# A six-layer decoder on one core: which engines split B and C of the Mamba phase, and which shifts the first attention pass

## The chip, the cores and the metric

The kernel runs on one core of a Trainium2 chip, as one launch. The metric is the device time of the launch in microseconds (us). The time before is the median of three runs, 3578.6 us (3575.33 to 3594.6).

## What is computed

The reference is a decoder of two layers over 16 sequences of 256 tokens of width 256, each layer with three sublayers and a layer norm behind each. The change touches the first two sublayers, which the kernel works on in one phase: a Mamba block and a cross-attention whose probabilities are a log-softmax.

```python
# Mamba (layer 0), per sequence; 512 inner channels, 16 states
xx, res = split(x @ in_w.T);  xx = silu(conv(xx) + conv_b)
delta, B, C = split(xx_dbl);  delta = softplus(delta @ dt_w.T + dt_b)
carry = exp(delta * A) * carry + delta * B * u        # over 256 tokens
y = sum over states of carry * C;  y = (y + u * D) * silu(res)
x = layernorm(x + y @ out_w.T)
# cross-attention (layer 0), 16 heads of 16
p = log_softmax(where(mask == 0, -1e9, q @ k.T / 4));  x = layernorm(x + (p @ v) @ Wo.T + bo)
```

## The kernel before

The first phase takes about half of the time. It is a software pipeline: every engine runs the same loop `slots()` over iterations `it` from -1 to 18, with 16 slots `n` each, one for each state of the scan. In iteration `it`, the scans are those of sequence `it`; the Mamba preparation (projection, convolution, delta, B, C) is that of the next one, `p = it + 1`; the output projection, layer norm and the projections of the attention are those of `m = it - 1`; the attention itself is that of `a_ = it - 2`; its output and layer norm are those of `e = it - 3`. Each engine works strictly in the order of its program, and semaphores tell it when what it needs is there. So all five kinds of work are present in the 13 iterations from 2 to 14; attention is missing in 0 and 1, and the preparation in 15.

One slot, for state `g = 16 it + n`:
- ScalarE: `dA` of state g + 1, four instructions of 255 tokens (L586).
- GpSimd: `u * B` of state g + 2 into one of three buffers `hs` (L712). It waits for the scan of g (`scanned`) and for TensorE's sum of g - 1 (`summed`).
- VectorE: the scan of g (L487, `tensor_tensor_scan` over 128 x 1024), then the multiply by C (L498), C being read from PSUM.
- TensorE: spreads C of g + 1 over the partitions (L330) and adds the multiplied state g - 1 to y (L337, four matmuls through the identity).
- Attention: in slots 0 to 7 two heads each of the first pass (scores on TensorE L289 and L290, row maxima on VectorE L508, exp and row sums on ScalarE L595); in slots 8 to 15 two heads each of the second pass (scores L298, products with the mask on VectorE L513, values on TensorE L314).

Around the change:
- Shifts. The first pass leaves `nmax` (minus the row maxima) and `sums`. In slot 8 ScalarE takes the logarithm of the sums (L600); VectorE then sets the maxima of fully hidden rows to zero (L559, one `scalar_tensor_tensor`) and subtracts (L562), which gives `nlse`. TensorE turns `nlse` (L470, slot 9), VectorE copies it to `lseT` (L503, slot 10), and TensorE's scores of slot 10 go into the bank that this copy frees.
- Split of B and C. In slot 9 ScalarE copies B, C and the low-rank part of delta to `dbc` (L667). In slot 10 VectorE splits the 32 rows of B and C into three bf16 parts that add up to the fp32 value, rows 0 to 95 of `bc3`: a cast (L566), the rest (L568), its cast `bc_mid` (L570), a copy of that (L572), and what then remains (L573). TensorE uses `bc3` from slot 15 on, through L330.
- Delta. TensorE projects it in slots 10 and 11 into bank `G` (L394), ScalarE takes Abs and Relu of each half (L678, L679), and in slot 12 Exp and Ln of the whole (L683, L685), which needs a load of the function table each way. GpSimd adds and multiplies (L753, L757).
- `neg_v`: in slot 12 TensorE computes it into the same bank `G` (L455), after the Relu of slot 11, and ScalarE copies it out (L641) ahead of the Exp of slot 12.

The semaphore of the split is counted in fours (`bc`), and TensorE waits for the fourth:

```python
pe.wait_ge(S("bc"), 4 * ((g + 1) // NS) + 4)
```

## Time and profile before

| | us |
|---|---|
| median of 3 runs (lowest, highest) | 3578.6 (3575.33, 3594.6) |
| the profiled execution, its own time | 3581.26 |
| span in the profile | 3580.0 |
| busy: TensorE / its weight loads | 2778.1 (78%) / 1920.8 (54%) |
| busy: VectorE | 2414.7 (67%) |
| busy: ScalarE | 1790.6 (50%) |
| busy: GpSimd | 1433.4 (40%) |

PE is TensorE, PEld its weight loads, DVE VectorE, ACT ScalarE, POOL GpSimd, SP the engine that issues the DMAs. Busy time counts every instruction from its start to its end, and so also the time that one which has been issued waits for a port. In the slices of the page VectorE is busy nine tenths of most slices in the first 1700 us, the phase of the change, and less behind it. The trace's timeline gives start, duration, engine, line, operation, output<-inputs, shape, and in brackets how long the engine sat idle before it and what ended that.

### The profile page before, as it was taken

To read this page: it belongs to the slowest core of one execution; us is meant where nothing else is said; L and a number is where in the kernel's file an instruction comes from. 1 tells how busy PE (TensorE), PEld (TensorE's weight loads), DVE (VectorE), ACT (ScalarE), POOL (GpSimd) and SP (SyncE) were. 2 spreads that over 40 slices of the span, in tenths; PEclk is the share of its full clock that TensorE was granted. 3 is DMA by queue.
4 is the path that set the end of the run, shared out by engine and by line. 5 is a ranking of instruction groups with operands and counts; after the bars stand their busy time and mean duration, and the time that the engine had idled before them with its cause. 6 is when DMAs were issued, how large, how long until landed. Compare 5 with 4: busy or idle time off the path is not lost.

```text
span 3580.0 us, 51276 instructions
## 1 busy us (share of the span) xinstructions
PE 2778.1 (78%) x17846; PEld 1920.8 (54%) x17846; DVE 2414.7 (67%) x4090; ACT 1790.6 (50%) x4144; POOL 1433.4 (40%) x943
## 2 busy tenths in 40 slices
PE   4778888888888888877668944788888888738990
PEld 2344455544445555444358933566666666527980
DVE  3999899989989999998476554445455455523336
ACT  3566666656666666665325452244453444423435
POOL 2565555556555555554005552112122121241006
PEclk8789898989889998888669965899999999869995
DMA  2033231233333213332223344333443443334224
GB/s 75 30 65 65 63 67 48 52 62 65 71 62 71 57 43 67 68 56 53 38 79 121 120 144 139 78 85 95 93 101 88 100 98 82 88 107 140 76 70 139
DMA packets 303889, 288.41 MB, mean 81 GB/s; under 512 B 78388, under 2 KB 275140, under 8 KB 300564
## 3 DMA queue, kind: packets, MB, share of 16 engines
q1 hardware_dynamic: 290678, 249.72, 29.0%
q0 software_dynamic: 12960, 35.41, 3.4%
q8 instruction: 150, 2.46, 0.3%
q14 instruction: 101, 0.83, 0.1%
HBM read 197.73 MB, written 87.29 MB: 80 GB/s over the span
## 4 chain that ended last, share of the span: by engine, by line
PE 48%; DVE 28%; issue 6%; ACT 5%; DMA 4%; POOL 3%; SPq 1%; DVEq 0%; POOLq 0%; ACTq 0%
DVE hs L487 9%; PE bank L337 6%; PE bank L183 3%; PE bank L175 3%; DVE nmaxC L508 3%; DVE hs L498 2%; DVE topX L1826 2%; PE bank L1745 2%; PE bank L2201 2%; PE bank L2203 2%; PE bank L2202 2%; PE bank L1639 1%; DVE probsC L513 1%; PE bank L1620 1%; PE bank L377 1%
## 5 line engine op out<-in xcount | busy, mean ns | idle before, releaser
L712 POOL TENSOR_TENSOR hs<-u,b_all 128x1024 f32<-128x1024 f32 x256 | 606.6, 2370 | 547.3 <-DVE hs L487 343.8
L487 DVE TENSOR_TENSOR_SCAN hs<-dA,hs 128x1024 f32<-128x1024 f32 x256 | 678.6, 2651 | 65.1 <-ACT dA L586 43.8
L337 PE MATMUL bank<-hs,ident 128*128 128x512 f32 x1024 | 574.2, 690 | 2.0 <-DVE hs L498 2.0
L586 ACT ACTIVATE dA<-delta,w_A_log 128x255 f32<-128x255 f32 x1024 | 433.7, 505 | 82.3 <-DVE hs L487 81.9
L595 ACT ACTIVATE bank<-bank,nmaxC 128x256 f32<-128x256 f32 x512 | 228.0, 445 | 336.9 <-DVE nmaxC L508 336.6
L498 DVE TENSOR_TENSOR hs<-hs,bank 128x1024 f32<-128x1024 f32 x256 | 312.5, 1221 | 25.4 <-DVE hs L487 0.5
L337 PEld LDWEIGHTS bank<-hs,ident 128*128 128x128 f32 x1024 | 202.8, 220 | 168.8 <-issue 155.1
L330 PE MATMUL bank<-bc,consts 96*128 96x256 bf16 x256 | 77.1, 302 | 165.5 <-DVE hs L498 165.1
L508 DVE TENSOR_REDUCE nmaxC<-bank 128x2 f32<-128x512 f32 x256 | 165.4, 685 | 55.2 <-PE bank L290 55.1
L513 DVE TENSOR_TENSOR probsC<-bank,keepT 128x512 f32<-128x512 f32 x256 | 164.3, 683 | 32.6 <-PE bank L298 32.3
L1826 DVE TENSOR_REDUCE topX<-bank 128x3 f32<-128x384 f32 x256 | 129.9, 551 | 78.6 <-PE bank L1610 78.4
L2410 POOL DMA_INDIRECT w_raw<-sorted_y,y_index x64 | 63.0, 984 | 258.3 <-DMA sorted_y<-y_tile 239.1
L289 PE MATMUL bank<-k_packed,q_packed 96*128 96x256 bf16 x512 | 133.3, 292 | 16.8 <-DMA k_packed<-scratch_q 9.8
L330 PEld LDWEIGHTS bank<-bc,consts 96*128 96x128 bf16 x256 | 25.4, 100 | 223.4 <-DVE hs L498 137.2
L154 POOL TENSOR_TENSOR rstdG<-rstdG,root 128x2 f32<-128x2 f32 x16 | 11.1, 693 | 331.0 <-DVE rstdG L148 331.0
L1942 ACT ACTIVATE probsX<-bank 128x384 f32<-128x384 f32 x256 | 114.3, 505 | 49.9 <-PE bank L1623 49.9
L1620 PE MATMUL bank<-q_packed,k_packed 96*128 96x256 bf16 (+1 forms) x512 | 121.4, 249 | 21.7 <-ACT probsG L1948 17.6
L365 PE MATMUL bank<-xT_in,w_in_w 128*128 128x256 f32 x512 | 123.1, 384 | 16.1 <-DMA w_out_w<-in_out_wT 13.8
L290 PE MATMUL bank<-hide,consts 128*128 128x256 bf16 x512 | 133.1, 291 | 0.0
L1871 DVE TENSOR_TENSOR attG<-attG,sumG 128x512 f32<-128x512 f32 x16 | 11.1, 692 | 178.8 <-ACT sumG L1953 178.8
L298 PEld LDWEIGHTS bank<-q_packed,k_packed 96*128 96x128 bf16 x512 | 53.0, 109 | 140.1 <-issue 70.1
L2001 ACT ACTIVATE q_parts<-q_proj 128x512 bf16<-128x512 f32 x32 | 20.2, 630 | 214.7 <-DVE q_proj L1898 194.2
(457 smaller groups left out, 7736.3 us busy)
## 6 DMA issues: line engine op xcount, KB each, us to landing
b_all<-scratch_b SPq DMA_DIRECT2D x64, 512.0 KB, 3.8
sorted_y<-y_tile SPq DMA_DIRECT2D x141, 128.0 KB, 1.7
scratch_q<-q_parts SPq DMA_DIRECT2D x96, 128.0 KB, 2.0
q_packed<-scratch_q SPq DMA_DIRECT2D x96, 128.0 KB, 4.7
scratch_q<-k_parts SPq DMA_DIRECT2D x96, 128.0 KB, 7.1
k_packed<-scratch_q SPq DMA_DIRECT2D x96, 128.0 KB, 5.1
x_tile<-sorted_x SPq DMA_DIRECT2D x71, 128.0 KB, 2.1
ctxT<-in_ctxT SPq DMA_DIRECT2D x32, 256.0 KB, 6.3
```

Source lines behind the costliest of these rows:

```text
L289: nc.tensor.matmul(dst, q_packed[b % 2][:, h, q * P:(q + 1) * P], k_packed[b % 2][:, h, :], start=True, stop=False)
L290: i = nc.tensor.matmul(dst, identb, hide[b % 2][:, q, :], start=False, stop=True)
L337: i = nc.tensor.matmul(Y[half].t[:, :], ident[:, :], flat(hs[(g - 1) % 3][:, 2 * half:2 * half + 2, :]), start=state == 0, stop=state == N ...
L487: nc.vector.tensor_tensor_scan(flat(h[:, :, :]), flat(dA[g % 2][:, :, :]), flat(h[:, :, :]), 0.0, ALU.mult, ALU.add).then_inc(S("scanned"), 1)
L498: nc.vector.tensor_tensor(h[:, :, :], h[:, :, :], CB[g % 2].t[:, 0:T].unsqueeze(1).broadcast_to([P, DT, T]), ALU.mult).then_inc(S("multipl ...
L508: nc.vector.tensor_reduce(nmax[:, :, j], halves(HB[j % 2].t[:, :]), AX.X, ALU.max, negate=True).then_inc(S("nmax"), 1)
L513: nc.vector.tensor_tensor(probs[(16 * a_ + j) % 7][:, :, :], halves(HB[j % 2].t[:, :]), keepT[a_ % 2][:, :, :], ALU.mult).then_inc(S("prob ...
L586: i = nc.scalar.activation(dA[(g + 1) % 2][:, d, 1:], delta[b % 2][:, d, 1:], ACT.Exp, scale=A[:, d, (g + 1) % NS:(g + 1) % NS + 1])
L595: i = nc.scalar.activation(k.t[:, q * T:(q + 1) * T], k.t[:, q * T:(q + 1) * T], ACT.Exp, bias=nmax[:, q, h:h + 1], accum_out=sums[:, q, h ...
L712: nc.gpsimd.tensor_tensor(hs[(g + 2) % 3][:, :, :], u[b % 2][:, :, :], b_all[:, (g + 2) % 8, :].unsqueeze(1).broadcast_to([P, DT, T]), ALU ...
L1620: nc.tensor.matmul(k.t[:, at:at + n], k_packed[b % 2][:, h, c * P:(c + 1) * P], q_packed[b % 2][:, h, q0:T], start=True, stop=False)
L1826: nc.vector.tensor_reduce(top[s][:, :, at], k.t[:, 0:T + P].rearrange("p (k n) -> p k n", k=3), AX.X, ALU.max, negate=True).then_inc(S("to ...
```

## The change

The split of B and C goes to ScalarE and GpSimd, over slots 10 to 12. ScalarE casts the first part in slot 10; GpSimd subtracts it in slot 11; ScalarE casts the rest twice (to `bc_mid` and to rows 32 to 63); GpSimd subtracts in slot 12, in place; ScalarE casts what remains. VectorE's five instructions of slot 10 go. The shifts go to GpSimd in slot 8, as three instructions with a new tile `shown`: a comparison, a product and a subtraction. VectorE waits for the shifts of the sequence before ahead of its row maxima, and TensorE's wait is counted in threes.

```diff
-                        pe.wait_ge(S("bc"), 4 * ((g + 1) // NS) + 4)
+                        pe.wait_ge(S("bc"), 3 * ((g + 1) // NS) + 3)
...
                                 dve.wait_ge(S("scores1"), 16 * a_ + j + 1)
+                                dve.wait_ge(S("nlse"), 2 * a_)
...
-                    if n == 8 and real(a_):
-                        dve.wait_ge(S("ln_sums"), a_ + 1)
-                        nc.vector.scalar_tensor_tensor(nmax[:, :, :], nmax[:, :, :], -HIDE / 2, nmax[:, :, :], ALU.is_lt,
-                                                       ALU.mult).then_inc(S("nlse"), 1)
-                        dve.wait_ge(S("nlse"), 2 * a_ + 1)
-                        nc.vector.tensor_tensor(nlse[:, :, :], nmax[:, :, :], sums[:, :, :], ALU.subtract).then_inc(S("nlse"), 1)
-                    if n == 10 and real(p):
-                        b3 = bc3[p % 2]
-                        dve.wait_ge(S("low"), p + 1)
-                        nc.vector.tensor_copy(b3[0:32, :], dbc[0:32, :]).then_inc(S("bc"), 1)
-                        dve.wait_ge(S("bc"), 4 * p + 1)
-                        nc.vector.tensor_tensor(bc_rest[:, :], dbc[0:32, :], b3[0:32, :], ALU.subtract).then_inc(S("bc"), 1)
-                        dve.wait_ge(S("bc"), 4 * p + 2)
-                        nc.vector.tensor_copy(bc_mid[:, :], bc_rest[:, :]).then_inc(S("bc_mid"), 1)
-                        dve.wait_ge(S("bc_mid"), p + 1)
-                        nc.vector.tensor_copy(b3[32:64, :], bc_mid[:, :]).then_inc(S("bc"), 1)
-                        nc.vector.tensor_tensor(b3[64:96, :], bc_rest[:, :], bc_mid[:, :], ALU.subtract).then_inc(S("bc"), 1)
...
-                        act.wait_ge(S("bc"), 4 * p)
+                        act.wait_ge(S("bc_rest"), 2 * p)
                         nc.scalar.activation(dbc[:, :], G.t[0:2 * NS + RANK, 0:T], ACT.Copy).then_inc(S("low"), 1)
+                    if n == 10 and real(p):
+                        act.wait_ge(S("low"), p + 1)
+                        nc.scalar.activation(bc3[p % 2][0:32, :], dbc[0:32, :], ACT.Copy).then_inc(S("bc"), 1)
+                    if n == 11 and real(p):
+                        act.wait_ge(S("bc_rest"), 2 * p + 1)
+                        nc.scalar.activation(bc_mid[:, :], bc_rest[:, :], ACT.Copy).then_inc(S("bc_mid"), 1)
+                        nc.scalar.activation(bc3[p % 2][32:64, :], bc_rest[:, :], ACT.Copy).then_inc(S("bc"), 1)
+                    if n == 12 and real(p):
+                        act.wait_ge(S("bc_rest"), 2 * p + 2)
+                        nc.scalar.activation(bc3[p % 2][64:96, :], bc_rest[:, :], ACT.Copy).then_inc(S("bc"), 1)
...
+                    if n == 8 and real(a_):
+                        pool.wait_ge(S("ln_sums"), a_ + 1)
+                        nc.gpsimd.tensor_scalar(shown[:, :, :], nmax[:, :, :], -HIDE / 2, None, ALU.is_lt).then_inc(S("shown"), 1)
+                        pool.wait_ge(S("shown"), a_ + 1)
+                        nc.gpsimd.tensor_tensor(nmax[:, :, :], nmax[:, :, :], shown[:, :, :], ALU.mult).then_inc(S("nlse"), 1)
+                        pool.wait_ge(S("nlse"), 2 * a_ + 1)
+                        nc.gpsimd.tensor_tensor(nlse[:, :, :], nmax[:, :, :], sums[:, :, :], ALU.subtract).then_inc(S("nlse"), 1)
...
+                    if n == 11 and real(p):
+                        pool.wait_ge(S("bc"), 3 * p + 1)
+                        nc.gpsimd.tensor_tensor(bc_rest[:, :], dbc[0:32, :], bc3[p % 2][0:32, :], ALU.subtract).then_inc(S("bc_rest"), 1)
+                    if n == 12 and real(p):
+                        pool.wait_ge(S("bc_mid"), p + 1)
+                        pool.wait_ge(S("bc"), 3 * p + 2)
+                        nc.gpsimd.tensor_tensor(bc_rest[:, :], bc_rest[:, :], bc_mid[:, :], ALU.subtract).then_inc(S("bc_rest"), 1)
```

Where the new instructions stand on their engines, in an iteration with all stages at work (line numbers behind the change are those of the changed kernel; `u * B` is L712 before and L706 after). On ScalarE, from the Abs and Relu of slot 11 to the Exp of slot 12, before:

```order
L678 ACTIVATE delta1<-bank4,w_dt_b 128x256 [waits dt_proj]
L679 ACTIVATE work1<-bank4,w_dt_b 128x256
L678 ACTIVATE delta1<-bank4,w_dt_b 128x256
L679 ACTIVATE work1<-bank4,w_dt_b 128x256
L586 ACTIVATE dA1<-delta0,w_A_log 128x255 [waits scanned]
L586 ACTIVATE dA1<-delta0,w_A_log 128x255 x3
L641 ACTIVATE v_neg1<-bank4 128x512 [waits attT,neg_v]
L683 ACTIVATE delta1<-delta1 128x1024 [waits abs]
```

And after:

```order
L657 ACTIVATE bc_mid<-bc_rest 32x256 [waits bc_rest]
L658 ACTIVATE bc31<-bc_rest 32x256
L672 ACTIVATE delta1<-bank4,w_dt_b 128x256 [waits dt_proj]
L673 ACTIVATE work1<-bank4,w_dt_b 128x256
L672 ACTIVATE delta1<-bank4,w_dt_b 128x256
L673 ACTIVATE work1<-bank4,w_dt_b 128x256
L570 ACTIVATE dA1<-delta0,w_A_log 128x255 [waits scanned]
L570 ACTIVATE dA1<-delta0,w_A_log 128x255 x3
L625 ACTIVATE v_neg1<-bank4 128x512 [waits attT,neg_v]
L661 ACTIVATE bc31<-bc_rest 32x256 [waits bc_rest]
L677 ACTIVATE delta1<-delta1 128x1024 [waits abs]
```

Two casts that wait for GpSimd's first subtraction now stand ahead of the Abs and Relu, and one that waits for the second stands between `v_neg` and Exp.

On GpSimd, slots 8 to 12 after the change; before it, the same rows stood in the same order without the five whose outputs are `shown`, `nmax`, `nlse` and `bc_rest`:

```order
L706 TENSOR_TENSOR hs1<-u0,b_all 128x1024 [waits scanned,summed]
L711 TENSOR_SCALAR shownC<-nmaxC 128x32 [waits ln_sums]
L713 TENSOR_TENSOR nmaxC<-nmaxC,shownC 128x32 [waits shown]
L715 TENSOR_TENSOR nlseC<-nmaxC,sumsC 128x32 [waits nlse]
L737 TENSOR_TENSOR q_parts<-q_proj,q_parts 128x512 [waits q_rest,q_part]
L706 TENSOR_TENSOR hs2<-u0,b_all 128x1024 [waits scanned,summed]
...
L706 TENSOR_TENSOR hs1<-u0,b_all 128x1024 [waits scanned,summed]
L753 TENSOR_TENSOR bc_rest<-dbc,bc31 32x256 [waits bc]
L706 TENSOR_TENSOR hs2<-u0,b_all 128x1024 [waits scanned,summed]
L757 TENSOR_TENSOR bc_rest<-bc_rest,bc_mid 32x256 [waits bc,bc_mid]
L706 TENSOR_TENSOR hs0<-u0,b_all 128x1024 [waits scanned,summed]
```

The first subtraction stands behind the `u * B` of slot 11, the second behind that of slot 12, and the shifts between the `u * B` of slots 8 and 9.

## Rows read from the trace of the kernel before

**Rows 1.** Waits, 200 to 1600 us: total us, times, longest us

```profile
DVE hs L487 <- ACT dA L586: 39.6, 15, 3.7
```

**Rows 2.** Timeline of VectorE, one iteration: start us, us, then the instruction

```profile
1158.40 2.29 DVE L487 TENSOR_TENSOR_SCAN hs<-dA,hs 128x1024 f32<-128x1024 f32 x1 [2.50 <-ACT dA L586]
...
1233.88 2.27 DVE L487 TENSOR_TENSOR_SCAN hs<-dA,hs 128x1024 f32<-128x1024 f32 x1
...
1243.59 2.29 DVE L487 TENSOR_TENSOR_SCAN hs<-dA,hs 128x1024 f32<-128x1024 f32 x1
...
1247.12 1.28 DVE L513 TENSOR_TENSOR probsC<-bank,keepT 128x512 f32<-128x512 f32 x2
1248.32 2.28 DVE L487 TENSOR_TENSOR_SCAN hs<-dA,hs 128x1024 f32<-128x1024 f32 x1
...
1260.34 2.29 DVE L487 TENSOR_TENSOR_SCAN hs<-dA,hs 128x1024 f32<-128x1024 f32 x1 [2.49 <-ACT dA L586]
```

**Rows 3.** Timeline of ScalarE, same iteration

```profile
1232.03 1.70 ACT L586 ACTIVATE dA<-delta,w_A_log 128x255 f32<-128x255 f32 x4
...
1234.16 0.36 ACT L667 ACTIVATE dbc<-bank 48x256 f32<-48x256 f32 x1
...
1247.24 0.48 ACT L678 ACTIVATE delta<-bank,w_dt_b 128x256 f32<-128x256 f32 x1 [2.59 <-PE bank L394]
...
1253.29 0.60 ACT L641 ACTIVATE v_neg<-bank 128x512 f32<-128x512 f32 x1 [2.90 <-PE bank L455]
```

**Rows 4.** Timeline of TensorE, same iteration

```profile
1237.85 0.61 PE L298 MATMUL bank<-q_packed,k_packed 96*128 96x256 bf16 x4 [2.46 <-DVE lseTC L503]
...
1239.39 2.07 PE L394 MATMUL bank<-dbc,dt_w 16*128 16x256 f32 x4
...
1241.59 3.62 PE L337 MATMUL bank<-hs,ident 128*128 128x512 f32 x4
1245.00 1.06 PE L298 MATMUL bank<-q_packed,k_packed 96*128 96x256 bf16 x4
...
1251.26 1.99 PE L455 MATMUL bank<-negT,V 128*128 128x256 f32 x8
```

**Rows 5.** Windows, same iteration: stretch, busy by engine, PEclk third from the end

```profile
1242.00:1244.00 2.00, 2.00 (x3) 0.67 (x2) 1.91 (x4) 2.00 (x6) 0.71 (x1) 0.50 1.23 116
```

**Rows 6.** Groups of VectorE, 200 to 1600 us: busy us, mean ns | idle before

```profile
L568 DVE TENSOR_TENSOR bc_rest<-dbc,bc 32x256 f32<-32x256 f32 x14 | 18.8, 1341 | 0.5
...
L570 DVE CAST bc_mid<-bc_rest 32x256 bf16<-32x256 f32 x14 | 17.3, 1232 | 0.5
L559 DVE SCALAR_TENSOR_TENSOR nmaxC<-nmaxC 128x32 f32<-128x32 f32 x13 | 15.0, 1153 | 0.0
...
L566 DVE CAST bc<-dbc 32x256 bf16<-32x256 f32 x14 | 11.6, 831 | 0.0
...
L573 DVE TENSOR_TENSOR bc<-bc_rest,bc_mid 32x256 bf16<-32x256 f32 x14 | 5.8, 417 | 0.4
...
L572 DVE COPY bc<-bc_mid 32x256 bf16<-32x256 bf16 x14 | 4.0, 285 | 0.5
...
L562 DVE TENSOR_TENSOR nlseC<-nmaxC,sumsC 128x32 f32<-128x32 f32 x13 | 2.5, 192 | 0.4
```

**Rows 7.** Timeline of GpSimd, start of the kernel

```profile
21.61 0.37 POOL L702 TENSOR_SCALAR w_A_log<-w_A_log 128x64 f32<-128x64 f32 x1
```

**Rows 8.** Timeline of GpSimd, the iteration of rows 2

```profile
1231.25 2.37 POOL L712 TENSOR_TENSOR hs<-u,b_all 128x1024 f32<-128x1024 f32 x1 [2.62 <-DVE hs L487]
...
1237.79 2.35 POOL L712 TENSOR_TENSOR hs<-u,b_all 128x1024 f32<-128x1024 f32 x1
...
1246.02 2.36 POOL L712 TENSOR_TENSOR hs<-u,b_all 128x1024 f32<-128x1024 f32 x1 [3.31 <-DVE hs L487]
```

**Rows 9.** Timeline of VectorE, iteration 1

```profile
152.43 2.42 DVE L487 TENSOR_TENSOR_SCAN hs<-dA,hs 128x1024 f32<-128x1024 f32 x1
```

**Rows 10.** Timeline of GpSimd, iteration 1

```profile
152.65 4.36 POOL L719 TENSOR_TENSOR work<-work,gate 128x1024 f32<-128x1024 f32 x1
```

More of the change, by code:

```diff
@@ L252, in first_phase @@
             k_parts, q_parts = (sb(n + "_parts", [P, 3, FT, T], BF16) for n in "kq")
-            nmax, sums, nlse = (sb(n + "C", [P, TT, H]) for n in ("nmax", "sums", "nlse"))
+            nmax, sums, nlse, shown = (sb(n + "C", [P, TT, H]) for n in ("nmax", "sums", "nlse", "shown"))
             lseT = sb("lseTC", [H, T])
@@ L841, in first_phase @@
                     e.wait_ge(S(f"x2_store{i}"), 8 * BATCH)
-            once = ("u_silu gate_silu x_proj low delta du gated out_proj bc_mid x_proj kept_sum neg_v v_neg cols attT "
+            once = ("shown u_silu gate_silu x_proj low delta du gated out_proj bc_mid x_proj kept_sum neg_v v_neg cols attT "
                     "o_proj x1_turned x1T q_proj k_proj v_proj v_added")
@@ L846, in first_phase @@
                                              "scores1", "scores2", "nmax", "exp1", "probs")})
-            retire({name: 4 * BATCH for name in ("in_proj", "bc", "abs", "relu", "skip", "v_padded", "valued")})
+            retire({"bc": 3 * BATCH, "bc_rest": 2 * BATCH})
+            retire({name: 4 * BATCH for name in ("in_proj", "abs", "relu", "skip", "v_padded", "valued")})
         ROWS = BATCH * TT
```

## The prediction

> **What bounds the kernel now.** The first part of the page gives VectorE the most work of the Mamba stretch (nine tenths of most slices up to 1700 us), but a busy engine need not be the one that sets the end, so I read the waits first. Between 200 and 1600 us the scans of VectorE (L487) wait for ScalarE's decays dA 39.6 us in 15 times, about once per iteration, 3.7 us at the longest [rows 1]. Then I followed one iteration, that of 1160 to 1262 us, on four engines. On VectorE the wait stands before the scan of slot 14, which begins at 1260.34 after 2.49 us idle [rows 2]. Its dA is late on ScalarE: v_neg (L641) begins at 1253.29, after 2.90 us of waiting for TensorE's L455, and from there Exp, Ln, two table loads and dA follow one another for 7.05 us [rows 3]. TensorE in turn waits 2.46 us for lseT, starts at 1237.85, and then has work in a row up to the end of L455 at about 1253.2 (1251.26 + 1.99) [rows 4]. In the middle of it the granted clock is 0.50, the 1.2 GHz level [rows 5], so that the four matmuls of L337 take 3.62 us. It fell after that wait for lseT.
>
> So one chain leads from lseT in slot 10 over TensorE and ScalarE to the scan of slot 14. The five splitting instructions of VectorE stand in slot 10 behind lseT and behind the products that TensorE needs: they lie beside the chain. From slot 14 to slot 8 the change moves nothing, so that an iteration becomes longer by what its slot 14 comes later.
>
> **Slots 8 and 9: the shifts.** VectorE loses L559 and L562, 15.0/13 + 2.5/13 = 1.35 us [rows 6]. But the scan of slot 10 cannot profit: its dA ends at 1232.03 + 1.70 = 1233.73 [rows 3] and it started at 1233.88 [rows 2], so 0.15 us is all there is. Against it stand three new GpSimd instructions of 32 elements. The nearest rows bound one of them: 64 elements took 0.37 [rows 7], and by the 2.35 us that 1024 elements take [rows 8] 32 would be 0.07. I take 0.3, nearer to the row of like size. The scan of slot 9 comes earlier and gets in after the first (see the port below), so two of the three, 0.6 us, push the L712 of slot 9 from 1231.25 to 1231.85; it ends at 1234.2 and the scan of slot 10 waits for it: **+0.2 us**, between -0.15 and +0.5. The new wait of VectorE ahead of the row maxima asks for shifts made eight slots earlier, and costs nothing.
>
> **The port.** VectorE's scan and a GpSimd instruction exclude each other here. A scan issued at 152.43 took 2.42 us in place of 2.29 [rows 9], because an L712 was just ending; the GpSimd instruction that came next, issued at 152.65, needed 4.36 us for work of 2.35 [rows 10]. So a waiting scan goes ahead of GpSimd's next instruction, and that waits the whole scan out.
>
> **Slots 10 to 12: the splitting.** VectorE loses 11.6 + 18.8 + 17.3 + 4.0 + 5.8 = 57.5 us in 14 iterations, 4.1 us each [rows 6]. Followed through the iteration shown:
> - TensorE keeps its times, since lseT does.
> - The scan of slot 11 is ready at 1243.59 - 4.1 = 1239.5 [rows 2], and waits for the L712 that runs from 1237.79 [rows 8]: it ends at 1242.4.
> - The products of slot 11 must now wait for their scores, whose matmuls end at 1245.00 + 1.06 = 1246.06 [rows 4]; half of the 1.28 us that two products take [rows 2] later, at 1246.7, the scan of slot 12 is ready. It was issued at 1248.32: of 4.1 us, 1.6 are left.
> - GpSimd's L712 of slot 11 needs the sum of slot 10, which ends at 1241.59 + 3.62 = 1245.2 [rows 4], so it runs to 1247.6 (it was issued at 1246.02 before [rows 8]). The scan of slot 12 waits for it and ends at 1249.9.
> - The first subtraction (32x256) stands behind L712 on GpSimd, and by the rows on the port behind that scan: 1249.9 to 1250.5, at 256 elements of 2.35/1024 us.
> - ScalarE has been standing at this subtraction, **with everything behind it waiting**. Two copies of about 0.3 each (48x256 took 0.36 [rows 3]) end at 1251.1. Only now come the four Abs and Relu of the second half of delta, which began at 1247.24 before [rows 3]: four of 0.48, overlapping, 1.5 us, to 1252.6.
> - TensorE's L455 writes the bank that these four read. It starts at 1252.6, not 1251.26, and v_neg follows at about 1254.5, not 1253.29: +1.25 us. ScalarE's dA of slot 13 ends at 1254.3 and is just out of the way.
> - The third copy stands between v_neg and Exp: +0.3. The second subtraction is ready for it, at about 1253.4 behind the L712 of slot 12.
>
> The scan of slot 14 comes 1.55 us later by this, and 1.75 with the shifts. The bounds of this term: the subtraction gets in ahead of the scan, which leaves the copy alone, 0.3; or everything is as above and the subtraction takes as long as one of 512 elements, 1.2, which makes 2.2.
>
> At two places the Trainium skill speaks against the change. Its page GPSIMD Engine Reference (Engine selection) keeps two-input elementwise work off GpSimd because it is about twice as slow there as on VectorE. No run here shows such a 32x256 subtraction on GpSimd; by that page twice VectorE's uncontended 0.42 would be an estimated 0.83 in place of my 0.6, and the iteration 0.25 us longer still. Its page ScalarE: Activation LUTs (Rules for kernel authors) prefers VectorE for cheap elementwise work. Here the trace differs: VectorE's two casts took 0.83 and 1.23 us on average because GpSimd held the port, and ScalarE's like copy 0.36; what a ScalarE copy costs here is its place ahead of dA, not its length.
>
> **The sum.** There are 13 iterations with all stages at work. In three of them the wait before slot 14 is the long one, since the clock stays low longer and L455 is late by itself; there I count 0.2 + 0.3 = 0.5 us. So 10 x 1.75 + 3 x 0.5 = 19 us. The two iterations without attention, the start and the end I take as nothing, between -3 and +3 (in the first VectorE's 4 us do come back, in the second ScalarE's wait costs). The layers behind the Mamba phase are untouched. The profiled execution took 3581.3 us, which makes 3600; it stands 2.7 us above the median of the three runs, 3578.6. I predict **3598 us**.
>
> **The rivals.**
> - *The subtraction is in time.* It follows L712 on the same engine at once, and might be served before a scan that is already waiting. Then only the third copy and the shifts stay: 13 x 0.5 = 6 us, 3585. Against it speak the two rows on the port; for it, that the order of the two at the port rests on a margin of less than 1 us.
> - *Faster: the clock stays up.* The low clock in slots 10 to 12 costs about half of 2.07 + 3.62 + 1.06, some 3 us [rows 4, 5]. If the wait for lseT moves so that the clock does not fall, or VectorE's relief shortens the waits that made it fall, this comes back: 1.75 - 3 = -1.25 in 13 iterations, -16 us, 3562. It decides from the point where TensorE's stretch from slot 10 to L455 ends over 1.75 us earlier. Against it: TensorE's part of slot 9 ends earlier, lseT does not, so the wait becomes longer, not shorter.
> - *Slower still: the clock falls more often.* L455 now waits, and in slot 13 TensorE waits longer for the multiply of a later scan. One more low stretch on the chain costs the same 3 us; in eight of 13 iterations it adds 24, 3622.
> - The listings show the instructions moved as the diff says, so that the change does nothing is no case.
>
> **How the numbers follow.** Forecast 47%, subtraction in time 25%, clock up 13%, clock down more often 15%. A measurement of this kernel tells about 0.5% from no change, that is 18 us: over 3596.5 is slower, under 3560.7 faster. The forecast's own range, 3588 to 3606, lies about two thirds above the upper mark, so slower has 0.31 + 0.15 = 0.46, the same 0.16 + 0.25 = 0.41. The faster case counts 0.13, though it may end just short of the mark. The range goes from 3568, which takes in part of the faster case, to 3619, which takes in most of the slow one.
>
> **What would show it.** Right: the first subtraction on GpSimd mostly begins where a scan of slot 12 ends; ScalarE's bc_mid waits for it some 5 us; the four Abs and Relu behind it come 4 to 5 us later than TensorE's L394; L455 waits for ScalarE; the scan of slot 14 still waits for dA. Wrong: no wait of a scan for dA in slot 14, a subtraction that begins right at the end of L712, or a granted clock that does not fall in slot 10. If the iteration gets shorter than the 101.9 us from 1158.40 to 1260.34 [rows 2] with the clock falling as before, the chain is not the one I named.

## The result, and the profile after

The changed kernel takes **3622.2 us** (median of four runs, 3619.9 to 3625.1) against 3578.1 for the kernel before (four runs, 3575.33 to 3594.6): 1.0104 times as long by the comparison of the runs, 95% interval 1.0079 to 1.0129 (the two medians alone make 1.0123). Slower, as forecast, but by about 44 us where I had 19; the time lies 3 us above the upper end of the range. Later rounds ran the kernel before 18 or 19 times each, with medians of 3580.4 to 3583.9; against those the loss is 38 to 42 us. The profiled execution has a span of 3621.5 us, 41.5 more than that of before.

The first part of the page shows VectorE relieved, as the change means to (2414.7 us before), and GpSimd and ScalarE with more:

```profile
PE 2787.6 (77%) x17846; PEld 1928.4 (53%) x17846; DVE 2357.4 (65%) x3978; ACT 1817.0 (50%) x4208; POOL 1541.4 (43%) x1023
```

The waits of the changed kernel between 200 and 1620 us (engine, line, releaser: total us, times, longest us) answer to [rows 1]:

```profile
DVE hs L487 <- ACT dA L570: 90.7, 42, 6.7
ACT bc_mid L657 <- POOL bc_rest L753: 79.8, 14, 7.9
DVE probsC L514 <- PE bank L298: 50.3, 47, 2.6
...
PE bank L298 <- DVE lseTC L503: 38.8, 13, 3.1
...
PE bank L455 <- ACT work L673: 29.4, 11, 8.3
```

The scans now wait 90.7 us for dA, not 39.6. ScalarE stands 79.8 us at the first subtraction (L753), 5.7 us in each of 14 iterations, and TensorE's L455 waits for the Relu behind it in 11. Now one iteration, beside [rows 2, 3, 4, 8]. To compare, I count from the lseT copy, which began at 1237.39 in the iteration shown of before and begins at 1151.75 here: 85.64 us apart. The copy before, then VectorE's timeline after:

```profile
1237.39 0.41 DVE L503 COPY lseTC<-bank 16x256 f32<-16x256 f32 x1
```

```profile
1148.03 2.48 DVE L487 TENSOR_TENSOR_SCAN hs<-dA,hs 128x1024 f32<-128x1024 f32 x1 [0.59 <-ACT dA L570]
...
1151.75 0.41 DVE L503 COPY lseTC<-bank 16x256 f32<-16x256 f32 x1
...
1153.85 2.57 DVE L487 TENSOR_TENSOR_SCAN hs<-dA,hs 128x1024 f32<-128x1024 f32 x1
...
1160.36 1.29 DVE L514 TENSOR_TENSOR probsC<-bank,keepT 128x512 f32<-128x512 f32 x2 [2.62 <-PE bank L298]
1161.56 3.11 DVE L487 TENSOR_TENSOR_SCAN hs<-dA,hs 128x1024 f32<-128x1024 f32 x1
...
1177.38 2.29 DVE L487 TENSOR_TENSOR_SCAN hs<-dA,hs 128x1024 f32<-128x1024 f32 x1 [3.35 <-ACT dA L570]
```

These are the scans of slots 10, 11, 12 and 14. The scan of slot 11 comes 4.1 us earlier than before (1153.85 + 85.64 = 1239.49, not 1243.59). Behind the 2.62 us of waiting for scores the scan of slot 12 is issued only 1.1 us earlier, and it ends 0.3 us earlier (1250.31, not 1250.60). GpSimd in the same stretch:

```profile
1160.18 2.34 POOL L706 TENSOR_TENSOR hs<-u,b_all 128x1024 f32<-128x1024 f32 x1 [1.59 <-PE bank L337]
1162.49 2.64 POOL L753 TENSOR_TENSOR bc_rest<-dbc,bc 32x256 f32<-32x256 f32 x1
...
1167.41 0.66 POOL L757 TENSOR_TENSOR bc_rest<-bc_rest,bc_mid 32x256 f32<-32x256 f32 x1
```

The scan issued at 1161.56 waits for L706 to end at 1162.52 and then goes first, up to 1164.67. The first subtraction, issued at 1162.49, ends at 1165.13. The second, of the same size with no scan beside it, takes 0.66. ScalarE:

```profile
1165.17 0.42 ACT L657 ACTIVATE bc_mid<-bc_rest 32x256 bf16<-32x256 f32 x1 [5.53 <-POOL bc_rest L753]
1165.61 0.41 ACT L658 ACTIVATE bc<-bc_rest 32x256 bf16<-32x256 f32 x1
1166.05 0.47 ACT L672 ACTIVATE delta<-bank,w_dt_b 128x256 f32<-128x256 f32 x1
...
1169.76 0.60 ACT L625 ACTIVATE v_neg<-bank 128x512 f32<-128x512 f32 x1 [0.57 <-PE bank L455]
1170.38 0.41 ACT L661 ACTIVATE bc<-bc_rest 32x256 bf16<-32x256 f32 x1
1170.82 1.06 ACT L677 ACTIVATE delta<-delta 128x1024 f32<-128x1024 f32 x1
```

Two copies, then the four Abs and Relu, a dA (left out here), v_neg, the third copy and Exp. And TensorE, with the clock below:

```profile
1152.21 0.61 PE L298 MATMUL bank<-q_packed,k_packed 96*128 96x256 bf16 x4 [3.08 <-DVE lseTC L503]
...
1159.94 0.60 PE L298 MATMUL bank<-q_packed,k_packed 96*128 96x256 bf16 x4
...
1167.76 1.97 PE L455 MATMUL bank<-negT,V 128*128 128x256 f32 x8 [2.17 <-ACT work L673]
```

The windows of that stretch (the third figure from the end is the granted clock) answer to [rows 5]:

```profile
1152.00:1154.00 2.00, 1.79 (x20) 0.84 (x20) 1.51 (x4) 0.61 (x1) 2.00 (x1) 0.76 0.34 96
1154.00:1158.00 4.00, 4.00 (x14) 2.03 (x8) 3.63 (x2) 1.51 (x5) 4.00 (x3) 0.50 0.83 130
```

Every step of the forecast is there; how the sizes differ is in the section on why the prediction came out as it did.

Where the 41.5 us of the two profiled executions lie: the twelve iterations between the scan of slot 14 in iteration 2 and that in iteration 14 grew from 103.46 to 105.81 us each, by 2.35, and the 13 full iterations together by 30.4; the first two and the end add 2.9 (33.3 us at the last scan, which starts at 1701.1 against 1667.8). The other 8.2 lie behind the last scan. The attention that is left there takes as long as before (its last scores, L298, start 106.1 us behind the last scan, 106.2 before), and the layers behind it the change doesn't touch. Over the 13 profiles of this study the time from the last scan to the end lay between 1898.8 and 1924.0 us, 1912.2 before and 1920.4 after, so 8.2 is within what it differs by from one execution to the next.

The table that most experiments are read from is worked out from the starts of the scans in each trace, as means over those twelve iterations, in us. "14 to 8" is from the scan of slot 14 to that of slot 8 of the next iteration.

| kernel | 14 to 8 | 8 to 10 | 10 to 14 | iteration | ratio to before |
|---|---|---|---|---|---|
| before | 62.37 | 13.68 | 27.40 | 103.46 | 1 |
| after | 62.54 | 13.54 | 29.73 | 105.81 | 1.0104 |
| e1 shifts alone | 62.29 | 13.54 | 27.06 | 102.90 | 1.0004 |
| e2 split alone | 62.57 | 13.66 | 29.59 | 105.82 | 1.012 |
| e3 ScalarE's order | 62.70 | 13.54 | 27.01 | 103.26 | 1.0019 |
| e4 subtraction first | 62.66 | 13.54 | 29.14 | 105.34 | 1.0091 |
| e5 no split | 62.46 | 13.68 | 26.91 | 103.05 | 1.0014 |
| e6 before, lseT earlier | 62.97 | 14.01 | 28.82 | 105.81 | 1.0084 |
| e7 after, lseT earlier | 62.76 | 13.55 | 28.69 | 105.00 | 1.0072 |
| e8 three edits | 63.80 | 13.54 | 24.99 | 102.33 | 0.994 |
| e9 before, v_neg later | 65.38 | 13.68 | 24.50 | 103.57 | 1.0029 |
| e10 after, v_neg later | 63.27 | 13.54 | 28.45 | 105.26 | 1.0147 |
| e11 e8, v_neg later | 65.31 | 13.54 | 22.82 | 101.67 | 0.9942 |

Each ratio is to runs of the kernel before in the same round: their medians were 3580.4 us for e1 to e4, 3583.7 for e5 to e8 and 3583.9 for e9 to e11.

### The profile page after: what moved, and what is told of

The parts are those of the page before. It is cut to its first block, busy times and chain, and to the rows that moved or that the text cites. A ratio compares the mean times of both kernels' runs of the same rounds, so it can differ in the third digit from the quotient of the medians.

```text
span 3621.5 us, 51339 instructions
## 1 busy us (share of the span) xinstructions
PE 2787.6 (77%) x17846; PEld 1928.4 (53%) x17846; DVE 2357.4 (65%) x3978; ACT 1817.0 (50%) x4208; POOL 1541.4 (43%) x1023
## 3 DMA queue, kind: packets, MB, share of 16 engines
q8 instruction: 150, 2.46, 0.3%
## 4 chain that ended last, share of the span: by engine, by line
PE 46%; DVE 25%; ACT 9%; issue 6%; POOL 5%; DMA 3%; SPq 1%; DVEq 0%; POOLq 0%; ACTq 0%
DVE hs L487 8%; PE bank L337 5%; PE bank L175 3%; PE bank L183 3%; DVE nmaxC L509 3%; DVE topX L1835 2%; DVE hs L498 2%; PE bank L1754 2%; PE bank L2210 2%; ACT dA L570 2%; PE bank L2212 2%; PE bank L2211 2%; PE bank L1648 1%; PE bank L377 1%; PE bank L365 1%
## 5 line engine op out<-in xcount | busy, mean ns | idle before, releaser
L706 POOL TENSOR_TENSOR hs<-u,b_all 128x1024 f32<-128x1024 f32 x256 | 608.1, 2376 | 468.8 <-PE bank L337 250.3
L487 DVE TENSOR_TENSOR_SCAN hs<-dA,hs 128x1024 f32<-128x1024 f32 x256 | 695.3, 2716 | 146.1 <-ACT dA L570 97.3
L337 PE MATMUL bank<-hs,ident 128*128 128x512 f32 x1024 | 572.5, 688 | 2.0 <-DVE hs L498 2.0
L337 PEld LDWEIGHTS bank<-hs,ident 128*128 128x128 f32 x1024 | 204.4, 222 | 170.4 <-issue 157.4
L330 PE MATMUL bank<-bc,consts 96*128 96x256 bf16 x256 | 78.0, 305 | 165.8 <-DVE hs L498 163.7
L330 PEld LDWEIGHTS bank<-bc,consts 96*128 96x128 bf16 x256 | 25.8, 101 | 220.7 <-DVE hs L498 112.1
L298 PEld LDWEIGHTS bank<-q_packed,k_packed 96*128 96x128 bf16 x512 | 52.2, 108 | 146.5 <-issue 72.1
```

Source lines behind the costliest of these rows:

```text
L337: i = nc.tensor.matmul(Y[half].t[:, :], ident[:, :], flat(hs[(g - 1) % 3][:, 2 * half:2 * half + 2, :]), start=state == 0, stop=state == N ...
L487: nc.vector.tensor_tensor_scan(flat(h[:, :, :]), flat(dA[g % 2][:, :, :]), flat(h[:, :, :]), 0.0, ALU.mult, ALU.add).then_inc(S("scanned"), 1)
L706: nc.gpsimd.tensor_tensor(hs[(g + 2) % 3][:, :, :], u[b % 2][:, :, :], b_all[:, (g + 2) % 8, :].unsqueeze(1).broadcast_to([P, DT, T]), ALU ...
```

## The experiments

**e1, the shifts alone; e2, the split alone.** Each half of the change by itself.

```diff
--- before
+++ e1
+                                dve.wait_ge(S("nlse"), 2 * a_)
...
-                        nc.vector.scalar_tensor_tensor(nmax[:, :, :], nmax[:, :, :], -HIDE / 2, nmax[:, :, :], ALU.is_lt,
...
-                        nc.vector.tensor_tensor(nlse[:, :, :], nmax[:, :, :], sums[:, :, :], ALU.subtract).then_inc(S("nlse"), 1)
...
+                        nc.gpsimd.tensor_scalar(shown[:, :, :], nmax[:, :, :], -HIDE / 2, None, ALU.is_lt).then_inc(S("shown"), 1)
...
+                        nc.gpsimd.tensor_tensor(nmax[:, :, :], nmax[:, :, :], shown[:, :, :], ALU.mult).then_inc(S("nlse"), 1)
...
+                        nc.gpsimd.tensor_tensor(nlse[:, :, :], nmax[:, :, :], sums[:, :, :], ALU.subtract).then_inc(S("nlse"), 1)
```

The edit of e2 is this one the other way round, made to the changed kernel.

> The kernel before with the shifts on GpSimd and nothing else of the change. Theory 1 (ScalarE waits for the first subtraction, and the Relu, L455, v_neg and the third copy come late behind it): the shifts cost nothing, since the scan of slot 10 waits for its dA either way; 3576 to 3582 us, with the scan of slot 14 after that of slot 8 as far as before, 39.9 us from 1220.22 less 1260.34 reversed, within 0.3. Theory 2 (the port: the product of the shifts, which waited a whole scan out in the changed kernel, delays GpSimd's u * B and with it later scans): 13 to 15 iterations by 0.5 to 1 us, 3585 to 3593 us.

> The changed kernel with the shifts back on VectorE, so only the split moved. Theory 1: nearly all of the loss stays, 3612 to 3625 us, and bc_mid waits about 5.5 us per iteration for the first subtraction. Theory 2: a third to a half of the loss goes, 3600 to 3608 us.

e1 took 3583.2 us against 3580.4, ratio 1.0004 (0.9985 to 1.0024); e2 3622.3, ratio 1.012 (1.0095 to 1.0145). So the shifts cost and bring nothing that can be measured in the time, and the loss is the split's. In the table e1 has 8 to 10 shorter by 0.14 us: VectorE's relief gives the 0.15 that was there to be had, and then the scan of slot 10 waits for dA; e1's wait for dA is met 28 times, not 15:

```profile
DVE hs L487 <- ACT dA L581: 46.9, 28, 3.7
```

**e3, ScalarE's order.** The changed kernel, with the two middle copies behind the Abs and Relu of slot 11, and the third at the end of slot 13, behind Exp, Ln, the dA of slot 14 and the skip.

```diff
-                    if n == 11 and real(p):
-                        act.wait_ge(S("bc_rest"), 2 * p + 1)
-                        nc.scalar.activation(bc_mid[:, :], bc_rest[:, :], ACT.Copy).then_inc(S("bc_mid"), 1)
-                        nc.scalar.activation(bc3[p % 2][32:64, :], bc_rest[:, :], ACT.Copy).then_inc(S("bc"), 1)
-                    if n == 12 and real(p):
-                        act.wait_ge(S("bc_rest"), 2 * p + 2)
-                        nc.scalar.activation(bc3[p % 2][64:96, :], bc_rest[:, :], ACT.Copy).then_inc(S("bc"), 1)
...
+                    if n == 11 and real(p):
+                        act.wait_ge(S("bc_rest"), 2 * p + 1)
...
+                    if n == 13 and real(p):
+                        act.wait_ge(S("bc_rest"), 2 * p + 2)
...
```

> The changed kernel with ScalarE's two middle copies behind the Abs and Relu of slot 11 in place of ahead of them, and the third copy in slot 13 behind the skip product in place of ahead of Exp. GpSimd does the same work in the same places. Theory 1: L455 no longer waits for the Relu and v_neg comes as in the kernel before; the loss of 2.35 us per iteration goes but for 0 to 0.5: 3577 to 3588 us. Theory 2 (ports) and theory 3 (TensorE's clock falls earlier or longer because its waits became longer): GpSimd, the scans and the wait for lseT are as in the changed kernel, so 3608 us or more.

3589.6 us, ratio 1.0019 (1.0001 to 1.0038). GpSimd and VectorE do the same work as in the changed kernel; only the place of three copies on ScalarE differs, and the ratio falls from 1.0104 to 1.0019, some 30 us; the time is just above the 3577 to 3588 that I had expected. The waits:

```profile
DVE hs L487 <- ACT dA L570: 55.3, 40, 5.3
...
ACT bc_mid L669 <- POOL bc_rest L754: 25.3, 14, 6.0
```

The subtraction still ends as late: the scan of slot 12 comes 7.50 us behind that of slot 11, 7.52 in the changed kernel. But what ScalarE has behind the wait is now only the dA of slot 13, v_neg and Exp, and no wait of TensorE's L455 for Relu is left.

**e4, the subtraction ahead of `u * B`.** The changed kernel, with the first subtraction ahead of the `u * B` of slot 11 on GpSimd.

```diff
+                    if n == 11 and real(p):
+                        pool.wait_ge(S("bc"), 3 * p + 1)
+                        nc.gpsimd.tensor_tensor(bc_rest[:, :], dbc[0:32, :], bc3[p % 2][0:32, :], ALU.subtract).then_inc(S("bc_rest"), 1)
                     if in_scan(g + 2):
...
-                    if n == 11 and real(p):
-                        pool.wait_ge(S("bc"), 3 * p + 1)
-                        nc.gpsimd.tensor_tensor(bc_rest[:, :], dbc[0:32, :], bc3[p % 2][0:32, :], ALU.subtract).then_inc(S("bc_rest"), 1)
```

> The changed kernel with the first subtraction ahead of the u * B of slot 11 on GpSimd, in the time in which GpSimd waits there for TensorE; ScalarE's order is as in the change. Theory 1: bc_mid waits 0 to 1 us, the Relu are on time, what stays is the third copy ahead of Exp with 0.4 us and two copies ahead of the Relu that L455 doesn't feel: 3580 to 3592 us. If only the copies' place and length mattered and not the wait, 3610 us or more.

3608.9 us, ratio 1.0091 (1.0063 to 1.012): a miss. The wait of bc_mid falls from 79.8 us to 6.0 and Relu is in time, but the second subtraction now meets the scan of slot 13. GpSimd, VectorE and ScalarE in one iteration:

```profile
1154.12 0.66 POOL L701 TENSOR_TENSOR bc_rest<-dbc,bc 32x256 f32<-32x256 f32 x1
...
1162.62 2.72 POOL L757 TENSOR_TENSOR bc_rest<-bc_rest,bc_mid 32x256 f32<-32x256 f32 x1
```

```profile
1162.61 2.28 DVE L487 TENSOR_TENSOR_SCAN hs<-dA,hs 128x1024 f32<-128x1024 f32 x1
1172.38 2.29 DVE L487 TENSOR_TENSOR_SCAN hs<-dA,hs 128x1024 f32<-128x1024 f32 x1 [4.97 <-ACT dA L570]
```

```profile
1165.38 0.41 ACT L661 ACTIVATE bc<-bc_rest 32x256 bf16<-32x256 f32 x1 [1.66 <-POOL bc_rest L757]
1165.81 1.06 ACT L677 ACTIVATE delta<-delta 128x1024 f32<-128x1024 f32 x1
```

The subtraction and the scan are issued within 0.01 us of each other, the scan goes first, and the third copy stands in front of Exp for 1.66 us (18.5 us in 13 times between 200 and 1620 us). A chain that alternates between two engines meets the port at each step; getting one step past it moves the meeting to the next.

**e5, no split.** The kernel before, with VectorE's five instructions left out from the third sequence on, and one row copied in their place.

```diff
-                    if n == 10 and real(p):
+                    if n == 10 and real(p) and p < 2:
...
+                    if n == 10 and real(p) and p >= 2:
+                        b3 = bc3[p % 2]
+                        dve.wait_ge(S("low"), p + 1)
+                        nc.vector.tensor_copy(b3[0:1, :], dbc[0:1, :]).then_inc(S("bc"), 4)
```

> The kernel before without VectorE's split from the third sequence on (a copy of one row stands in its place), and with nothing in its place on another engine: the second and third bf16 parts of B and C, and all but a row of the first, stay those of the first two sequences. This is what the relief of VectorE alone is worth. Theory 1 (the split lies beside the chain lseT, TensorE, ScalarE, dA of slot 14): nothing, 3572 to 3584 us, and the wait before the scan of slot 14 grows by what VectorE is early. Rival (VectorE with its nine tenths of busy time sets the iteration): 13 times some 4 us less, 3525 to 3540 us.

3589.4 us, ratio 1.0014 (0.9996 to 1.0032); 3572 to 3584 was expected. All of VectorE's work of the split is worth nothing to the kernel before: the products of the second pass then wait for their scores, 46.7 us in 45 times where it was 17.8 in 30. So in the kernel before, with all else in its place, the relief alone wins nothing.

**e6 and e7, lseT earlier.** The kernel before (e6) and the changed one (e7), with VectorE's copy of lseT ahead of the scan of slot 10, so that TensorE need not wait for it.

```diff
+                    if n == 10 and real(a_):
+                        dve.wait_ge(S("lse_turned"), a_ + 1)
+                        nc.vector.tensor_copy(lseT[:, :], HB[0].t[0:H, 0:T]).then_inc(S("lseT"), 1)
...
-                    if n == 10 and real(a_):
-                        dve.wait_ge(S("lse_turned"), a_ + 1)
-                        nc.vector.tensor_copy(lseT[:, :], HB[0].t[0:H, 0:T]).then_inc(S("lseT"), 1)
```

> The kernel before with the copy lseT in front of the scan of slot 10 in place of behind its multiply; the split stays on VectorE. Theory 1: TensorE no longer stands for 2.5 us in slot 10 and its clock need not fall there, so L455 and v_neg come 3 us or more earlier and the wait before slot 14 (2.5 us) goes, against 0.4 us by which the scan of slot 10 is later: 13 times 2 to 3 us less, 3540 to 3556 us. If VectorE sets the iteration: no change, 3575 to 3585 us.

> The changed kernel with the same move of lseT. Theory 1: TensorE's sum of slot 10, behind which the u * B, the scan of slot 12 and the first subtraction stand, comes 4 us or more earlier; the subtraction still loses to a scan and the third copy still stands ahead of Exp, but the wait before slot 14 is shorter: 3565 to 3595 us. If the loss came from the splitting chain whatever TensorE does, it stays at 3610 us or more.

e6 took 3613.7 us, ratio 1.0084 (1.0054 to 1.0113), e7 also 3613.7, ratio 1.0072 (1.0049 to 1.0096). Both are misses. In e7 the wait of bc_mid for the first subtraction grows from 79.8 to 110.4 us, in the same 14 times: ScalarE comes earlier and stands there longer, the case for which I had 3610 or more. e6 misses on the head of the chain as I had named it. The wait for lseT is gone, and a longer one has come on TensorE, in every full iteration:

```profile
1159.24 0.40 PE L330 MATMUL bank<-bc,consts 96*128 96x256 bf16 x1 [6.13 <-DVE hs L501]
1159.42 3.62 PE L337 MATMUL bank<-hs,ident 128*128 128x512 f32 x4
```

TensorE started earlier and then waited 6.13 us for the multiply of slot 11, which stands behind VectorE's split; L337 then took 3.62 us, not 1.88. In the kernel before, in the iteration of [rows 2], that multiply and TensorE's own work ahead of L330 end at the same time, 1247.20:

```profile
1245.98 1.22 DVE L498 TENSOR_TENSOR hs<-hs,bank 128x1024 f32<-128x1024 f32 x1
```

```profile
1245.99 1.21 PE L394 MATMUL bank<-dbc,dt_w 16*128 16x256 f32 x4
```

They end within 0.03 us of each other in nine of the 13 full iterations. So lseT is where TensorE waits in the kernel before, but in slot 11 a second path, through VectorE's split, is as long. That fits both e5 and e6: each shortens one of the two.

**e8, the three edits together.** The changed kernel with the three diffs above: lseT earlier (e7), the subtraction ahead of `u * B` (e4), and ScalarE's order (e3).

> The changed kernel with lseT in front of the scan of slot 10, the first subtraction ahead of the u * B of slot 11, ScalarE's two middle copies behind the Abs and Relu, and the third in slot 13. Theory 1: now that the chain is shorter than VectorE's own work, the 5.4 us per iteration that VectorE no longer does show in the time, less what the scans wait for dA: 3 to 5 us less than the kernel before in 13 iterations, 3515 to 3545 us, and less than the kernel before with lseT moved. If it is no better than that one, VectorE's relief is worth nothing even then.

3564.5 us, ratio 0.994 (0.9915 to 0.9964): faster than the kernel before. From slot 10 to slot 14 it takes 24.99 us, the kernel before 27.40 and the changed one 29.73. It is a miss all the same: I had expected 3515 to 3545, and the next waits (v_neg for L455 53.4 us in 13, bc_mid for the first subtraction 31.1 in 14) took up the rest. e8 is e6 with the shifts and the split moved to the places chosen here, and takes 1.4% less. So with lseT early VectorE's relief is worth something: the multiply of slot 11 no longer stands behind the split, as it does in e6. Not run was the kernel before with lseT and v_neg both moved, so whether it could be as fast without the change stays open.

**e9, e10 and e11, v_neg later.** In the kernel before, the changed one and e8, ScalarE's copy v_neg goes from slot 12, ahead of Exp, to the end of slot 13, behind Exp, Ln, dA and the skip (the product of u and D, `work`).

```diff
-                    if n == 12 and real(m):
-                        act.wait_ge(S("neg_v"), m + 1)
...
+                    if n == 13 and real(m):
+                        act.wait_ge(S("neg_v"), m + 1)
...
```

> The kernel before with one edit: ScalarE's copy v_neg goes from slot 12, ahead of Exp, to the end of slot 13. Theory 1 (the chain lseT, TensorE, L455, v_neg, Exp, dA sets the iteration of the kernel before): ScalarE's 2.9 us of waiting for L455 and the copy's 0.60 go from the front of Exp, the scan of slot 14 no longer waits 2.5 us for dA, and 13 iterations get 1.5 to 3 us shorter: 3540 to 3560. If the freed time is taken up by the next wait (the scan of slot 15 or 0, VectorE's own work, the attention's last link attT to e), the time stays at 3573 to 3585. The rival that VectorE's amount of work bounds the iteration: the wait goes, the time stays.

> The changed kernel with the same edit. Theory 1 (ScalarE stands at the first subtraction, and what is late by it reaches the scan of slot 14 by two ways: Abs and Relu late, so L455 late, so v_neg late; and the copies ahead of Exp): the first way is cut, the second stays. Exp then begins when ScalarE has come through the subtractions and dA, some 2 us earlier than in the changed kernel; 3575 to 3595. Rival (all of the loss is time that ScalarE stands ahead of Abs, Relu and Exp, L455 only follows): the time stays within 10 us of the changed kernel's 3622.

> The kernel with lseT earlier, the first subtraction ahead of u*B and the copies behind Abs and Relu (the one that took 3564), with the same edit as well. Its scan of slot 14 waited 2.7 us for dA behind v_neg, whose wait for L455 summed to 53 us in 13. Theory 1: that wait leaves the chain and 13 iterations lose 1.5 to 2.5 us: 3530 to 3548. If the next wait stands close behind (the third copy waiting for a subtraction that meets a scan, or the clock falling more often on a TensorE that waits), 3555 to 3570.

e9 took 3595.1 us, ratio 1.0029 (1.0004 to 1.0053): a miss. ScalarE's wait for L455 is gone and 10 to 14 takes 24.50 us in place of 27.40, so the chain through v_neg was what held the scan of slot 14. But all of it is lost between 14 and the next 8. The wait that takes its place, the scan of slot 14, GpSimd's timeline, and ScalarE's:

```profile
ACT work L685 <- POOL delta L754: 86.7, 14, 9.5
```

```profile
1158.85 3.12 DVE L487 TENSOR_TENSOR_SCAN hs<-dA,hs 128x1024 f32<-128x1024 f32 x1
```

```profile
1157.47 2.35 POOL L713 TENSOR_TENSOR hs<-u,b_all 128x1024 f32<-128x1024 f32 x1 [3.45 <-PE bank L337]
1159.78 4.34 POOL L754 TENSOR_TENSOR delta<-delta,work 128x1024 f32<-128x1024 f32 x1
```

```profile
1164.15 1.70 ACT L685 ACTIVATE work<-u,w_D 128x256 f32<-128x256 f32 x4 [6.18 <-POOL delta L754]
1165.76 0.57 ACT L690 ACTIVATE v_neg<-bank 128x512 f32<-128x512 f32 x1
1166.24 3.28 ACT L586 ACTIVATE dA<-delta,w_A_log 128x255 f32<-128x255 f32 x8
```

Ln ends at 1154.96, but GpSimd's addition behind it (L754) stands behind a `u * B` that waits for TensorE, and then behind the scan of slot 14, which no longer waits for dA and so takes the port. In the kernel before, where the scan waited for dA, that addition took 2.35 to 2.37 us; here it takes 4.33 to 4.42. The scan of slot 15 pays.

e10 took 3628.9 us, ratio 1.0147 (1.0094 to 1.02), where I had expected 3575 to 3595: by its time the rival holds. By its trace both hold in part. With L455 out of the way, Exp comes 18.25 us behind lseT on average over the 13 full iterations, 19.50 in the changed kernel, and 10 to 14 shrinks from 29.73 to 28.45. So the way through L455 and v_neg was worth 1.3 us, and the rest stays, since bc_mid still waits 81.0 us for the subtraction. Of the 1.3 us, 0.7 are lost again between 14 and the next 8, as in e9. The trace is of one of the two faster executions (3621); what made the other two, of 3637 and 3641, longer than the changed kernel no trace shows. e11 took 3560.0 us, ratio 0.9942 (0.992 to 0.9965), the same as e8 within the interval; not the 3530 to 3548 of Theory 1, but in the 3555 to 3570 that I had named in case the next wait stands close behind. There, too, the skip then waits for GpSimd's addition, 71.1 us in 14.

## Why the prediction came out as it did

**What bounds the kernel.** The chain that I named, lseT, TensorE, L455, v_neg, Exp, dA, is the last to end in the kernel before, and e9 shows that it holds the scan of slot 14. What I did not see is how close the others stand: VectorE's split, which I had put beside the chain and which ends with it in slot 11 (e6), and GpSimd's addition behind Ln (e9). For the change's cost that doesn't matter, since a chain that gets longer stays the longest; for every forecast of a gain it did, and e6, e8 and e9 missed by it.

**The shifts.** I took +0.2 us per iteration, between -0.15 and +0.5. Measured from slot 8 to 10: -0.14, the lower end. The error is in who was in the way: I let two of the three instructions push the `u * B` of slot 9. In the trace the product (L713) waits out the scan of slot 9 and takes 2.23 us on average; the two others take 0.29 and 0.25 (I had 0.3), and the scan of slot 10 is held by its dA, not by GpSimd.

**The split, step by step.** From the lseT copy on, in the time of the iteration of [rows 2 to 4]:

| step | predicted | measured (after, + 85.64) |
|---|---|---|
| scan of slot 11 issued | 1239.5 | 1239.49 |
| scores of slot 11 (L298) start | 1245.00 | 1245.58 |
| `u * B` of slot 11 starts | 1245.2 | 1245.82 |
| scan of slot 12 issued | 1246.7 | 1247.20 |
| first subtraction ends | 1250.5 | 1250.77 |
| Relu of the second half ends | 1252.6 | 1253.25 |
| L455 starts | 1252.6 | 1253.40 |
| v_neg starts | 1254.5 | 1255.40 |
| scan of slot 14 starts | 1261.89 (+1.55) | 1263.02 (+2.68) |

The order of events is right in each line; the sizes add up to 1.13 us too little. TensorE's later sum leaves 0.27 at the end of the subtraction: TensorE waited 3.08 us for lseT, not 2.46 [rows 4], its clock fell to 0.50 about 0.7 us earlier behind lseT, the values of slot 10 (L314) took 1.70 us and not 1.07, and I had let TensorE keep its times. Another 0.38 come by the end of Relu, since the two copies take 0.42 to 0.44 us from start to start and not 0.3: I sized them by the 0.36 of [rows 3] less a little, with no reason to take less. From there 0.25 go to the two handovers between ScalarE and TensorE: L455 starts 0.15 behind the Relu, where I had nothing, and v_neg 2.00 behind L455, where I had 1.9. The third copy and its place take 0.2 more.

**The sum.** The term that failed is the 10 x 1.75 of 10 x 1.75 + 3 x 0.5 = 19, an undersized price in the ordinary iterations: the ten grew by 3.12 us each, 31.2 in all. The three that I had set apart were the right ones. In iterations 3, 6 and 9 of the kernel before, the scan of slot 14 waited 3.71 us, the granted clock was at 0.50 for 13.7 to 17.1 us from slot 10 to 14, and that stretch took 29.6 to 31.2 us; in the ten others the clock was that low for 6.8 us and it took 26.5 to 26.7. But they did not grow by 0.5: they got 0.27 shorter each. Together that makes the 30.4.

Of the 3.12, the table above accounts for what all ten have in common: it has 1.13 more than I had. The rest goes with the clock. In six of the ten it was low as long as before, and 10 to 14 grew by 2.5 to 2.9. In the other four (4, 5, 12 and 13) it was low for about 14 us instead of 6.8, and the stretch grew by 3.8 to 4.5. That the clock made these four longer is read from the traces alone; no run was made for it.

My upper bound for the term, 2.2, had been made from the subtraction's length alone: it left out the errors of the other terms, and so did the range. The edges added 2.9, inside the 3 that I allowed. With 33 in place of 19 the forecast would have been 3612; the rest of the way to 3622 is less than the untouched layers differ from one execution to the next. The chances have a slip as well: of the range from 3588 to 3606, what lies above 3596.5 is 9.5 of 18 us, about half and not two thirds.

**The port.** 13 of the 14 first subtractions were issued while a scan had been waiting 0.75 to 0.97 us, and each time the scan went first; that decided against the first rival, the subtraction in time. By the Trainium skill, SBUF — State Buffer (SBUF: two separate sides), a VectorE instruction with two inputs in SBUF and a GpSimd instruction that reads SBUF share a port pair under an exclusive lock, held for the whole instruction. The trace agrees: a 32x256 subtraction takes 0.66 us without a scan and 2.64 behind one. The estimate of 0.83 from the Trainium skill's page GPSIMD Engine Reference (Engine selection) was too long here: 0.66 is 1.6 times VectorE's 0.42, near the 0.6 that I took.

**The other rivals.** The clock did not stay up: it fell in slot 10 or 11 nearly as before. On the whole it fell little more often either: in windows of half a microsecond over those twelve iterations it drops below 0.75 in 32 stretches before and 36 after, of which 12 and 15 begin in slots 10 to 13. So the 3622 that I gave to "the clock falls more often" came about for the most part in another way: the longer low stretches of four iterations, against shorter ones in iterations 3, 6 and 9, are not its 3 us in eight of 13. That rival's figure being right is chance; e3 removes most of the loss without touching what TensorE is given to do.

**What could be gained.** The loss was not the price of moving work to GpSimd, but of where ScalarE waits for it (e3). Moved with its place chosen, and with lseT ahead, the same work is faster than before (e8, 0.994).

## What to carry to other kernels

When a piece of work moves to an engine that executes in order, cost first what stands behind its wait there, and put the wait behind everything that others are waiting for; here three copies of 0.41 us cost an iteration 2.35 us, and e3 got nearly all of it back with the same copies in other places. A chain that alternates between two engines pays the port or the queue at every handover, so move all of its steps or check each one's neighbour, not only the first. And before counting a gain, look for the next chain: here TensorE's work and VectorE's multiply of slot 11 end within 0.03 us of each other in most iterations, and GpSimd's addition took up the 2.9 us that e9 had won from slot 10 to 14. e4, e6, e7, e9 and e10 each removed or shortened a wait that the profile showed and brought little, nothing or a loss, while three edits together made the changed kernel 1.6% faster.

## What the runs showed of the hardware that was not expected

That the waiting scan goes ahead of GpSimd's next instruction is not a rule. In the changed kernel it held in every case found between 200 and 1600 us where two GpSimd instructions follow one another at once while a scan waits, as in the kernel before. In e8 and e11 GpSimd kept the port, 14 and 26 times. GpSimd and VectorE in e11:

```profile
1130.89 2.34 POOL L711 TENSOR_TENSOR hs<-u,b_all 128x1024 f32<-128x1024 f32 x1
1133.20 2.33 POOL L763 TENSOR_TENSOR delta<-delta,work 128x1024 f32<-128x1024 f32 x1
```

```profile
1128.18 2.28 DVE L490 TENSOR_TENSOR_SCAN hs<-dA,hs 128x1024 f32<-128x1024 f32 x1
...
1132.91 4.78 DVE L490 TENSOR_TENSOR_SCAN hs<-dA,hs 128x1024 f32<-128x1024 f32 x1
```

The scan issued at 1132.91 waits until both GpSimd instructions have ended (1135.53) and takes 4.78 us. In these 40 cases it had been waiting 0.30 to 0.46 us when the first of the two ended. But scans that had waited up to 0.27 us (the one of 1128.18 waited 0.08) went first, and so, in other cases, did those of 0.41 us and more, and two of 0.34 and 0.35 us in e10. So the length of the wait alone does not decide it, and what does stays open: no run was made for it. The rival of the subtraction in time hung on this order, and what I gave against it was right for this kernel, not as a rule.
